# Shared bfloat16 copies of W_hh, fewer halves of x in step 5, and all four float16 casts of W_hh on ACT

**Profile.** The page is one execution under the profiler, slowest core; times in us unless marked ns, Lnnn a source line. Parts: engine busy times, 40 slices in busy tenths (PEclk is TensorE's granted clock), DMA queues, the critical chain, the costliest instruction groups (busy, mean ns, idle before and its releaser), DMA issues.

```text
span 239.7 us, 8062 instructions; the slowest of 8 cores (237.6 to 239.7 us)
## 1 busy us (share of the span) xinstructions
PE 178.0 (74%) x3238; PEld 115.5 (48%) x3238; DVE 171.6 (72%) x483; ACT 144.3 (60%) x374; POOL 113.6 (47%) x237
## 2 busy tenths in 40 slices
PE   7999978948697778776877777875555426985990
PEld 2433334415476667665766666754443312442450
DVE  1027788788968987988778898776557775689941
ACT  2002767677647886777567877726566674568710
POOL 2022733545636635555555555536778433475100
PEclk9999999985569999999999999979795985799797
DMA  5999999930000555500044555000000000000011
GB/s 116 284 327 331 268 295 272 168 134 3 0 3 3 180 176 178 175 10 1 5 152 118 187 170 176 4 3 15 15 14 9 19 14 13 0 1 3 0 44 53
DMA packets 9223, 23.59 MB, mean 98 GB/s; under 512 B 1100, under 2 KB 3028, under 8 KB 9052
## 3 DMA queue, kind: packets, MB, share of 16 engines
q1 hardware_dynamic: 9120, 23.00, 32.4%
q10 hardware_dynamic: 60, 0.03, 0.0%
HBM read 21.98 MB, written 0.52 MB: 94 GB/s over the span
## 4 chain that ended last, share of the span: by engine, by line
PE 27%; DVE 25%; POOL 21%; issue 16%; ACT 8%; POOLq 1%; DVEq 0%; ACTq 0%
PE banks L687 6%; DVE change_flat L1113 5%; POOL room_a L474 5%; POOL share_old L464 5%; PE banks L768 4%; POOL states L484 4%; PE banks L724 4%; PE banks L745 4%; PE banks L641 3%; DVE share_new L1096 3%; DVE whh_lo L1165 2%; DVE change_hi L1117 2%; DVE banks L1088 2%; ACT banks L901 2%; PE banks L670 2%
## 5 line engine op out<-in xcount | busy, mean ns | idle before, releaser
L687 PE MATMUL banks<-whh_hi,change_hi 128*32 128x256 f16 x640 | 27.1, 294 | 36.8 <-DVE change_hi L1117 36.7
L484 POOL TENSOR_TENSOR states<-share_new,share_old 128x128 f32<-128x128 f32 x50 | 22.8, 456 | 39.5 <-DVE change_flat L1113 38.4
L687 PEld LDWEIGHTS banks<-whh_hi,change_hi 128*32 128x32 f16 x640 | 14.1, 100 | 46.1 <-DVE change_hi L1117 43.4
L893 ACT ACTIVATE reset<-banks 128x128 f32<-128x128 f32 x47 | 13.0, 277 | 37.3 <-PE banks L687 37.2
L464 POOL TENSOR_TENSOR share_old<-update,states 128x128 f32<-128x128 f32 x45 | 21.0, 466 | 24.8 <-ACT update L895 24.5
L1004 ACT ACTIVATE raw<-raw,at 128x512 f32<-128x512 f32 x48 | 31.7, 711 | 0.0
L641 PE MATMUL banks<-stage 128*32 128x384 f32 x320 | 28.1, 488 | 0.0
L670 PE MATMUL banks<-gates,identf 128*128 128x256 f32 x60 | 22.8, 465 | 0.0
L1178 DVE TENSOR_SCALAR stage<-raw 128x512 bf16<-128x512 f32 x48 | 22.6, 470 | 0.0
L898 ACT ACTIVATE keep_new<-update,sc 128x128 f32<-128x128 f32 x50 | 20.1, 402 | 1.8
L997 ACT ACTIVATE scr<-raw 128x512 f32<-128x512 f32 x34 | 20.9, 620 | 0.0
(11 more groups left out here) (174 smaller groups left out, 394.2 us busy)
## 6 DMA issues: line engine op xcount, KB each, us to landing
raw<-w SPq DMA_DIRECT2D x24, 512.0 KB, 4.1
stage<-w_ih SPq DMA_DIRECT2D x4, 768.0 KB, 11.5
stage<-w_hh SPq DMA_DIRECT2D x3, 768.0 KB, 17.3
gains<-g SPq DMA_DIRECT2D x1, 1024.0 KB, 24.5
stage<-w_hh SPq DMA_DIRECT2D x2, 384.0 KB, 20.0
stage<-x_t SPq DMA_DIRECT2D x1, 640.0 KB, 6.3
gains<-g SPq DMA_DIRECT2D x2, 256.0 KB, 22.2
stage<-x_res SPq DMA_DIRECT2D x1, 512.0 KB, 6.4
```

What stands on the lines that cost most here:

```text
L484: pool.tensor_tensor(states[:, place(t), :], share_new[:, t % 2, :], share_old[:, :], ALU.add)\
L687: last = pe.matmul(all_sums(t)[tile(j), HN:UPDATE, :], state[:, tile(k)], w[:, k, j, 0:2 * P], start=False, stop=False, skip_group_check=True)
```

**Old kernel.**

| what | value |
|---|---|
| median of 3 runs | 242.41 us |
| the profiled execution's own time | 241.79 us |
| its span, slowest core (all cores) | 239.7 us (237.6 to 239.7) |
| busy PE, DVE, ACT, POOL | 178.0 (74%), 171.6 (72%), 144.3 (60%), 113.6 (47%) us |
| chain that ended last, by engine | PE 27%, DVE 25%, POOL 21%, issue 16%, ACT 8% |
| granted clock of PE, 42.7 to 49.3 us | 1.00 |
| granted clock of PE, 49.3 to 53.9 us | 0.87 |
| granted clock of PE, 53.9 to 63.3 us | 0.50 |
| granted clock of PE, 63.3 to 70.0 us | 0.52 |
| granted clock of PE, 70 to 100 us | 1.00 |
| POOL's cast of a quarter of W_hh to bfloat16 (L443), ACT's (L984) | 1.47, 1.47 us |
| DVE's two casts of eighths (L1383), together | 1.24 us |
| ACT's cast of a quarter of W_hh to float16 (L991) | 1.56 us |
| ACT's Abs of one piece (L997), with its accumulator read | 0.619 + 0.187 us |

**Computes.**

```python
def cell(h, x):                       # GRU cell, D = 512, scanned over 512 tokens, batch 4
    gi = x @ W_ih + b_ih
    gh = h @ W_hh + b_hh
    i_r, i_z, i_n = jnp.split(gi, 3, axis=-1)
    h_r, h_z, h_n = jnp.split(gh, 3, axis=-1)
    r, z = jax.nn.sigmoid(i_r + h_r), jax.nn.sigmoid(i_z + h_z)
    n = jnp.tanh(i_n + r * h_n)
    return (1.0 - z) * n + z * h
def _ternary_quant(w):                # w1, w2: 2048 x 512; w3: 512 x 2048
    s = jnp.mean(jnp.abs(w))
    return jnp.round(jnp.tanh(w / (s + EPS))) * jnp.arctanh(s)
def _linear_bit(x, w, g):
    return jnp.einsum('bsd,od->bso', _act_quant(_rmsnorm(x, g)), _ternary_quant(w))
h = _L0_cond_ref(cond_2048, x, ...)   # the states of all tokens
swish = jax.nn.silu(_linear_bit(h, w1, g1))
out = x + _linear_bit(swish * _linear_bit(h, w2, g2), w3, g3)
```

**Modification.** The bfloat16 copies of quarters 1 and 2 of W_hh are divided: ACT takes half of quarter 1 ahead of step 2's Tanh, the rest of it and half of quarter 2 behind it; POOL takes only the other half of quarter 2, behind change_done. Step 5 multiplies one half of x instead of two, steps 6 and 7 two each, and the small row products of step 5 stand behind that half. All four float16 casts run on ACT, in steps 6 to 9 (before: DVE one in step 6, ACT three in steps 6 to 8). The 12 splits run 1, 3, 3, 3, 2 in steps 6 to 10 instead of 3, 3, 3, 3 in steps 7 to 10. The Abs pieces are dealt differently over ACT and DVE, for all three weights.

```diff
@@ -310,8 +310,8 @@
 
 
         X_MATMULS = KC * KC
-        X_JOBS = {BLIND: [(6, 0)], BLIND + 1: [(6, 1), (7, 0)], BLIND + 2: [(7, 1), (8, 0)],
-                  BLIND + 3: [(8, 1), (9, 0)], BLIND + 4: [(9, 1)]}
+        X_JOBS = {BLIND: [(6, 0)], BLIND + 1: [(6, 1), (7, 0)], BLIND + 2: [(7, 1)],
+                  BLIND + 3: [(8, 0), (8, 1)], BLIND + 4: [(9, 0), (9, 1)]}
 
         def x_home(i):
 
@@ -329,9 +329,9 @@
         READY = (BOUND, 20, 34)
         MEAN = (12, 26, 40)
         AT_ONCE = 2
-        SPLIT_AT = (7, 7, 7, 8, 8, 8, 9, 9, 9, 10, 10, 10)
-        FIRST_BY_ACT = ((0, 1, 2), (3,), (4,), (5,), (6, 7, 8), (9, 10, 11), (12, 13))
-        FIRST_BY_DVE = ((),) * 6 + ((14, 15),)
+        SPLIT_AT = (6, 7, 7, 7, 8, 8, 8, 9, 9, 9, 10, 10)
+        FIRST_BY_ACT = ((0, 1, 2), (3,), (4,), (5,), (6,), (7, 8, 9), (10, 11, 12))
+        FIRST_BY_DVE = ((),) * 5 + ((13,), (14, 15))
         LOG = MEAN[-1] + 1
         NEWTON = 3
 
@@ -343,12 +343,12 @@
         def act_abs(i, since):
             if i == 0:
                 return FIRST_BY_ACT[since] if since < len(FIRST_BY_ACT) else ()
-            return [m for m in (3 * since - 2, 3 * since - 1) if 0 <= m < PIECES]
+            return [m for m in (3 * since, 3 * since + 1) if m < PIECES]
 
         def dve_abs(i, since):
             if i == 0:
                 return FIRST_BY_DVE[since] if since < len(FIRST_BY_DVE) else ()
-            return [m for m in (3 * since,) if m < PIECES]
+            return [m for m in (3 * since + 2,) if m < PIECES]
 
         ABS_BY_ACT = [(i, m) for i in range(3) for since in range(PIECES) for m in act_abs(i, since)]
         ABS_BY_DVE = [(i, m) for i in range(3) for since in range(PIECES) for m in dve_abs(i, since)]
@@ -437,10 +437,10 @@
             pool.tensor_copy(gates[:, :, quarter(0)], bias[:, quarter(0)].unsqueeze(1).broadcast_to([P, STEPS, P]))\
                 .then_inc(hn_sb, 1)
 
-            def round_roughly(k):
+            def round_roughly(k, j):
 
                 pool.wait_ge(whh_in[k], 16)
-                pool.tensor_copy(whh_rough[:, k, :, :], whh_raw[:, k, :, :]).then_inc(rough_done, 1)
+                pool.tensor_copy(whh_rough[:, k, j, :], whh_raw[:, k, j, :]).then_inc(rough_done, 1)
 
             def round_gates(t):
 
@@ -562,7 +562,7 @@
                         inv_rms(S, j, 1, 4, 5)
                 inv_rms(S, NBLK - 1, 1, 4, 5)
 
-            round_roughly(0)
+            round_roughly(0, slice(0, KC))
             for t in range(MAIN):
                 s = place(t)
                 if BLIND < t + 1 < BASE:
@@ -579,7 +579,8 @@
                     less_base(t, place(t + 1) == 0, place(t + 1), main_count.stored(t + 1 - STEPS))
                 if t + 1 == BLIND:
                     round_gates(BLIND)
-                    round_roughly(2)
+                    pool.wait_ge(change_done, 1)
+                    round_roughly(2, slice(KC // 2, KC))
                 whole_state(t, BLIND <= t + 1 < MAIN)
                 if BASE - 4 <= t < BASE - 4 + STEPS:
                     scale_x(t - BASE + 4)
@@ -793,16 +794,13 @@
             for t in range(BLIND, MAIN):
                 s, mode = place(t), kind(t)
                 if t == BLIND:
-                    pe.wait_ge(rough_done, KC + 1)
+                    pe.wait_ge(rough_done, KC + 3)
                 if t == BASE:
-                    pe.wait_ge(hi_by_act, 3)
-                    pe.wait_ge(hi_by_dve, 1)
+                    pe.wait_ge(hi_by_act, KC)
                 pe.wait_ge(change_done, main_count.inputs(t))
                 state, w = (rough_change(t), whh_rough) if mode == "coarse" else (change_hi[:, t % RING, :], whh_hi)
                 first_products(t, state, w).then_inc(first_ps, 1)
                 update_products(t, state, w).then_inc(update_ps, 1)
-                if t == BOUND:
-                    to_row(rowm[:, KC:KC + 1], max_done, 2)
                 if t in MEAN:
                     i = MEAN.index(t)
                     pe.wait_ge(abs_done, i + 1)
@@ -813,10 +811,11 @@
                     at_least(pe, gates_kept, main_count.stored(t - 3))
                     first_products(t - 1, change_hi[:, (t - 1) % RING, :], whh_lo)
                     update_products(t - 1, change_hi[:, (t - 1) % RING, :], whh_lo).then_inc(rest_ps, 1)
-                for n, job in enumerate(X_JOBS.get(t, [])):
+                for job in X_JOBS.get(t, []):
                     x_matmuls(*job)
-                    if t == BOUND and n == 0:
-                        everywhere(P + 1, 2)
+                if t == BOUND:
+                    to_row(rowm[:, KC:KC + 1], max_done, 2)
+                    everywhere(P + 1, 2)
                 if t + 1 == BASE:
                     pe.wait_ge(scales_done, 3)
                 if t + 1 < MAIN:
@@ -876,6 +875,11 @@
         def _(act):
             inv_c, inv_h, neg_h = (act.alloc_register(n) for n in ("inv_c", "inv_h", "neg_h"))
 
+            def round_roughly(k, j):
+
+                act.wait_ge(whh_in[k], 16)
+                act.activation(whh_rough[:, k, j, :], whh_raw[:, k, j, :], ACT.Identity).then_inc(rough_done, 1)
+
             def step(t, mode, c):
 
                 s = t if mode == "full" else place(t)
@@ -896,6 +900,8 @@
                     scale = 1.0 if mode == "coarse" else inv_c
                 act.wait_ge(update_done, t + 1)
                 act.activation(keep_new[:, :], update, ACT.Identity, scale=neg_h, bias=H_SCALE).then_inc(keep_done, 1)
+                if mode == "blind" and t == BLIND - 1:
+                    round_roughly(1, slice(0, KC // 2))
                 act.wait_ge(inner_done, t + 1)
                 added, cand = candidate_of(mode)
                 act.activation(cand, added, ACT.Tanh, scale=scale).then_inc(cand_done, 1)
@@ -980,12 +986,12 @@
                     act.reg_load(inv_c, INV_C[0:1, :].bitcast(I32))
                 step(t, kind(t), main_count)
                 if t == BLIND - 1:
-                    act.wait_ge(whh_in[1], 16)
-                    act.activation(whh_rough[:, 1, :, :], whh_raw[:, 1, :, :], ACT.Identity).then_inc(rough_done, 1)
+                    round_roughly(1, slice(KC // 2, KC))
+                    round_roughly(2, slice(0, KC // 2))
                 if BLIND - 1 <= t < BOUND:
                     total_weight(t - BLIND + 1)
-                if BOUND < t <= BOUND + 3:
-                    k = t - BOUND
+                if BOUND < t <= BOUND + KC:
+                    k = t - BOUND - 1
                     act.wait_ge(scales_done, 1)
                     act.wait_ge(total_done, BLIND)
                     act.activation(whh_hi[:, k, :, :], whh_raw[:, k, :, :], ACT.Identity, scale=W_SCALE)\
@@ -1156,10 +1162,7 @@
 
                 k, j3 = n // 3, n % 3
                 if j3 == 0:
-                    if k:
-                        dve.wait_ge(hi_by_act, k)
-                    else:
-                        dve.wait_ge(hi_by_dve, 1)
+                    dve.wait_ge(hi_by_act, k + 1)
                 parts = [x[:, k, :, :].rearrange("p j n -> p (j n)")[:, j3 * D:(j3 + 1) * D]
                          for x in (whh_lo, whh_raw, whh_hi)]
                 dve.scalar_tensor_tensor(out=parts[0], in0=parts[1], scalar=W_SCALE, in1=parts[2], op0=ALU.mult,
@@ -1441,9 +1444,6 @@
                     keep_gates(t - 2)
                 if mode == "last":
                     largest_change(t)
-                if t == BOUND + 1:
-                    dve.tensor_scalar(whh_hi[:, 0, :, :], whh_raw[:, 0, :, :], W_SCALE, None, ALU.mult)\
-                        .then_inc(hi_by_dve, 1)
                 for n in range(SPLITS):
                     if SPLIT_AT[n] == t:
                         split_weight(n)
```

More of the change, by code:

```diff
@@ L262, in gru_ffn_program @@
         abs_dve = sem("abs_dve")
-        by_h_done, rough_done, rough_gates_done, hi_by_act, hi_by_dve, carry_in = (
-            sem(n) for n in ("by_h_done", "rough_done", "rough_gates_done", "hi_by_act", "hi_by_dve", "carry_in"))
+        by_h_done, rough_done, rough_gates_done, hi_by_act, carry_in = (
+            sem(n) for n in ("by_h_done", "rough_done", "rough_gates_done", "hi_by_act", "carry_in"))
         ffn, ffn_again = FfnSemaphores(sem, ""), FfnSemaphores(sem, "_again")
```

**Forecast.** The recurrence was taken to set the end, each step handing from PE to ACT, DVE (with POOL) and back. Terms: -0.3 - 0.6 - 0.77 - 0.4 + 1.96 = -0.1 us, so 242.3 us; range 241.0 to 243.6.

**Outcome.** New time over old: 0.9875, so faster.

The kernel after takes 238.84 us (median of 4 runs, 238.08 to 239.29); the kernel before, with its fourth run, 242.27 (240.92 to 242.65). The ratio over the runs is 0.9875, with a 95% interval of 0.9827 to 0.9923 (that of the two medians alone is 0.986): 1.2% faster, where 242.3 us and no measurable change was forecast. The profiled execution itself took 239.02 us.

The account below looks back on a forecast made before the run.

Parts of the forecast that it names:

- The cost of 1.96 us in steps 20 and 34: Steps 20 and 34: two Abs pieces on ACT, 0.81 us each, delay reset and update by 0.98; +1.96 us in all.
- Steps 6 to 8: Step 6: ACT's first whh_hi cast holds up DVE's new split, so of 1.45 us gained only 0.6 is kept.
- Ahead of step 3: Before step 3: POOL's bfloat16 cast, halved and moved behind the transpose, meets DVE's two casts, 1.24 us together; -0.3 us.
- Step 12: Step 10: two splits instead of three start the whh_lo products 0.77 us earlier; another -0.4 if PE regains its clock earlier.
- The named way to a faster end: Steps 8 to 12: the kernel ends faster if the clock does not fall there; chance of faster 0.38.

**Why the prediction was wrong.**

The forecast was 242.3 us, no measurable change: gains of 2.1 us and a cost of 1.96. The kernel took 238.84, a ratio of 0.9875 (0.9827 to 0.9923). The main cause of the gain is the work that was taken from between two steps of the recurrence. With one half of x less between the products of steps 5 and 6, and the small row products of step 5 behind that half, step 6 comes 1.68 us earlier. When these two edits alone are undone, the changed kernel loses 1.24 us by step 20 (239.89 us, mean span 236.8 against 235.2), and when they alone are made in the kernel before, step 6 comes 1.67 us earlier and step 20 about 1.0. The float16 casts and splits are worth 1.0 to 1.2 us at step 20 when undone, the bfloat16 copies 0.4 to 0.9. The forecast had all three places and gave them too little, and its cost is not there where it was put.

- **The cost of 1.96 us in steps 20 and 34: the failed step.** It said that each Abs piece costs ACT 0.81 us with its accumulator read, so that two of them ahead of two Tanh pieces delay the next sigmoid (ACT's reset) by 0.98 us, twice, unreturned. (It counted 0.64 us of room ahead of that sigmoid; the row itself shows 0.67.) A piece costs 0.62 from start to start, since ACT's instructions overlap by about 0.1 us. The steps to the next reset were 0.46 and 0.51 us longer. And that is returned: the step behind each was 0.26 us shorter than before, and the old dealing of the pieces over ACT and DVE made DVE late ahead of the candidate of steps 26 and 40 (0.22 and 0.36 us), with one piece more on DVE. With the old dealing put back into the changed kernel, steps 20 to 41 take 0.2 us more, the mean span is unchanged (235.2) and the time is 237.71 and 238.53 us. So up to step 41 the term was +1.96 and measured about -0.2. Behind step 41, where the forecast put nothing, the old dealing is the cheaper one: the three kernels with it need 76.9 to 77.1 us from there to the end, the five with the new one 77.5 to 78.2. Over the whole kernel the new dealing thus costs about 0.4 to 0.7 us, an estimate from these means, and not 1.96.
- **Steps 6 to 8: mis-sized.** Of 1.45 us gained at step 6 it said that all but 0.6 is lost to ACT's cast and the split that waits for it. Step 6 gained 1.68 and kept 1.38 at step 8. ACT started the reset of step 7 at 46.09 us on core 3, 0.06 us behind the end of its products; adding up the listed durations of the Tanh and of the cast and the Abs piece behind it gives 46.47. Undoing the casts and splits moved step 8 by 0.01 us. What was lost by step 8 is the half of x that now stands in step 7: the step from reset 7 to reset 8 takes 3.63 us instead of 3.29, and just as much with the halves of x moved alone. How much of the 1.68 us is the half of x and how much the place of the row products, for which PE stood idle for 0.86 us in the old order, no run parts.
- **Ahead of step 3: mis-sized.** It counted -0.3 us, because POOL's late cast would meet DVE's two and take most of the 1.25 us back. The two took 1.62 us instead of 1.25, and the chain from share_new to the products shrank by 0.87 us (3.43 to 2.56) on the changed kernel's cores (by 0.81 on one), and by 0.4 at the least on cores of its variants.
- **Step 12: right in size, half wrong in reason.** The forecast was -0.77 for one split less in step 10 and -0.4 for the clock; measured -1.16. Moving a split back into step 10 and out of step 9 cost nothing (mean span 235.4, step 12 within 0.3 us), so it is the total of splits in steps 7 to 10. And the shares differ: undoing the casts and splits delays the products with whh_lo by 0.3 to 0.4 us, and the other 0.6 to 0.8 goes with the granted clock: with the part undone it is at 0.50 while they run on three cores of four, and in the changed kernel it is at 1.00 within 2 us of their start on half of the cores. That the sizes agree in sum is luck. The named way to a faster end, a clock that does not fall in steps 8 to 12, is not what happened: it fell to 0.50 on all 8 cores of the changed kernel.
- **The end.** 3.8 us ahead at step 41, 3.2 in the mean span. The 0.6 us go with the new dealing of the Abs pieces, as said above: 0.35 us of it is one longer gap between two DVE instructions of the feed-forward part, on every core of every kernel that has this dealing. Its cause, and where the rest is lost, stay open.

In sum: -0.8 by step 5, -1.4 at step 8, -1.2 at step 12, -0.4 from step 20 to 41 (0.2 of it one core of the kernel before that lost 1.6 us in one step with PE's clock at 0.50), +0.6 to the end: -3.2 us.

**What to carry to other kernels.**

In a recurrence that hands one state round the engines, price each piece of side work by what it adds between a ready input and the start of its consumer; 1.5 us of x products between two steps, with a wait of 0.86 us ahead of them, was worth 1.7 at once and 1.0 to 1.2 at step 20. When a cost is an engine's list of short instructions, measure it start to start and not by adding durations, and when a piece is moved from one engine to another, look for the place where the old engine was late with it: here that credit (0.6 us) and the shorter steps behind (0.5 us) outweighed the debit (1.0 us) up to step 41. Then compare the stretches in which nothing was changed as well, since here that is where the price stood. Where a total of side work on one engine paces several steps, only the total counts, so take one unit out of the stretch instead of moving it within.

**What the runs showed of the hardware.**

- ACTIVATION_READ_ACCUMULATOR is listed with 0.19 us, but an Abs piece with it is followed by the next ACTIVATE 0.62 us after its own start (92.99, 93.61, 94.22), the duration of the ACTIVATE alone.
- PE's clock is granted per core, not per chip: in one execution of the changed kernel core 0 was at 0.50 to about 63.8 us and at 1.00 after it, while core 4 was still at 0.50 up to about 67. The products from whh_lo to the next whh_hi took 2.43 us on the first and 2.98 on the second.
- A lower clock cost little where DVE set the pace: with the split moved to step 10, core 0 spent about 3.4 us between 46 and 76 us at 0.50 and core 0 of the changed kernel 13.7, yet their step 14 came 34.74 and 34.60 us behind step 5.
